# A decoder layer on one core: new instruction orders in the attention and state-space block, and three edits in the feed-forward

**Profiler page.** One profiled execution on the slowest core, in us unless ns is written; L12 is line 12 of the kernel. 1 busy time (PEld: TensorE's weight loads), 2 busy tenths in 40 slices (PEclk: granted clock), 3 DMA queues, 4 the chain that ended last, 5 costly groups with the idle time before them and its releaser, 6 DMA issues. The chain is left out here.

```text
span 1238.1 us, 16085 instructions
## 1 busy us (share of the span) xinstructions
PE 1053.4 (85%) x5753; PEld 719.5 (58%) x5753; DVE 941.6 (76%) x1163; ACT 628.0 (51%) x1295; POOL 389.2 (31%) x143
## 2 busy tenths in 40 slices
...
GB/s 227 16 45 91 82 59 91 48 1 100 139 104 53 96 44 15 104 144 80 52 96 43 35 85 119 76 167 151 128 2 59 78 1 102 1 93 8 37 32 34
DMA packets 39182, 90.96 MB, mean 73 GB/s; under 512 B 7049, under 2 KB 7325, under 8 KB 36290
## 3 DMA queue, kind: packets, MB, share of 16 engines
...
## 5 line engine op out<-in xcount | busy, mean ns | idle before, releaser
L1238 POOL TENSOR_TENSOR S<-du,Bbc 128x2048 f32<-128x2048 f32 x64 | 302.6, 4729 | 394.0 <-PE ps L759 329.6
L914 DVE TENSOR_TENSOR_SCAN S<-dA,S 128x1024 f32<-128x1024 f32 x128 | 292.4, 2316 | 11.7 <-POOL S L1238 8.3
L927 DVE SCALAR_TENSOR_TENSOR yT<-ps,CT,yT 128x512 f32<-128x512 f32 x240 | 168.2, 740 | 40.9 <-PE ps L759 39.6
L1143 ACT ACTIVATE dA<-dt,A_c 128x511 f32<-128x511 f32 x256 | 165.5, 713 | 47.5 <-DVE S L914 27.4
L759 PE MATMUL ps<-ident,S 128*128 128x128 f32 x1024 | 157.7, 300 | 31.5 <-DVE yT L927 27.7
L759 PEld LDWEIGHTS ps<-ident,S 128*128 128x128 f32 x1024 | 127.2, 154 | 76.8 <-issue 52.6
L905 DVE TENSOR_REDUCE nmax<-ps 128x2 f32<-128x256 f32 (+3 forms) x128 | 103.0, 816 | 77.3 <-PE ps L719 76.8
L1121 ACT ACTIVATE probs<-ps,nmax 128x128 f32<-128x128 f32 (+3 forms) x256 | 131.7, 522 | 59.0 <-DVE nmax L905 58.4
L1397 PE MATMUL ps<-xhi,whi 128*128 128x512 f32 x352 | 140.7, 400 | 3.3 <-issue 3.3
L1397 PE MATMUL ps<-xlo,whi 128*128 128x512 f32 x352 | 140.3, 398 | 0.0
L1131 ACT ACTIVATE PT<-ps 128x256 f32<-128x256 f32 (+3 forms) x128 | 89.4, 704 | 92.5 <-PE ps L728 68.7
(11 more groups left out here) (128 smaller groups left out, 1628.3 us busy)
## 6 DMA issues: line engine op xcount, KB each, us to landing
...
```

What stands on the lines that cost most here:

```text
L914: dve.tensor_tensor_scan(flat(S[:, G % SRING, c, :]), flat(dA[:, G % 2, c, :]), flat(S[:, G % SRING, c, :]), 0.0, ALU.mult, ALU.add).then_ ...
L927: dve.scalar_tensor_tensor(out=yT[:, t, :], in0=ps[:, 6 + t % 2, :], scalar=CT[b % 2][:, t, n:n + 1], in1=yT[:, t, :], op0=ALU.mult, op1=A ...
L1143: ins = act.activation(dA[:, G % 2, c, 1:], dt[b % 2][:, c, 1:], ACT.Exp, scale=A_c[:, c, n:n + 1])
L1238: pool.tensor_tensor(S[:, G % SRING, :, :], du[b % 2][:], Bbc[:, G % BRING, :].unsqueeze(1).broadcast_to([P, KC, SEQ]), ALU.mult).then_inc ...
```

**Old kernel.**

| what | us |
|---|---|
| time before, median of 3 runs (1238.44 to 1245.32) | 1239.28 |
| the profiled execution's own time | 1240.37 |
| its span in the trace | 1238.1 |
| TensorE, matmuls: busy (share of the span) | 1053.4 (85%) |
| VectorE: busy | 941.6 (76%) |
| ScalarE: busy | 628.0 (51%) |
| GpSimd: busy | 389.2 (31%) |
| mean granted TensorE clock (share of full) | 0.914 |

**Computes.**

```python
# x: (4, 512, 512), ctx_1024: (4, 512, 256)
x = x + attn(layernorm(x), Wq, bq, Wk, bk, Wv, bv, Wo, bo)   # 16 heads of 32, causal, ALiBi bias
x = x + xattn(ctx_1024, layernorm(x), ...)                   # state space, gated by silu of layernorm(x)
x = x + ffn(layernorm(x), ...)                               # 512 -> 1408 -> 512, integer weights

# xattn: 512 channels, 16 states
u  = silu(conv1d(in_proj_w @ ctx) + conv_b)                  # 4 taps
dt_low, B, C = split(x_proj_w @ u)
dt = softplus(dt_proj_w @ dt_low + dt_proj_b)
state = state * exp(dt * A) + (dt * u) * B                   # over 512 positions, for each of 16 states
y = (sum over states of state * C + D * u) * silu(z)

# ffn: W = (wq - 128) * scale, for gate, up and down
out = (silu(x @ Wg.T) * (x @ Wu.T)) @ Wd.T
```

**Change tried.** In the first block the lists OPENING, CYCLE and CLOSING hold the same steps in another order on every engine; the shortened diff shows OPENING whole, and of CYCLE, which is reordered throughout as CLOSING is, the transfer queue's list. In the feed-forward: the four column blocks of the first element are turned into four separate banks, and the first chunk's gate products wait for them one by one; ScalarE splits the first weight chunk ahead of these columns, and VectorE computes the scales ahead of splitting it; the branch tests the flag the other way round, so that the other form of the products stands first; and the last down products signal after each of four row tiles, which the tail waits for one by one.

```diff
--- before.py
+++ after.py
@@ -116,117 +116,115 @@
 OPENING = {
     "PE": """
         xin.0.0 xin.0.1 xin.1.0 xin.1.1 xin.2.0 xin.2.1 xin.3.0 xin.3.1 xdbl.0.0 xdbl.0.1 xdbl.0.2 xdbl.0.3 dt.0.0 CT.0.0 dt.1.0 dt.2.0 dt.3.0 xnT.0.0
-        xnT.1.0 xnT.2.0 xnT.3.0 q.0.0 q.0.1 q.0.2 q.0.3 k.0.0 k.0.1 k.0.2 k.0.3 q.1.0 q.1.1 turn_state.0.0 q.1.2 q.1.3 turn_state.0.1 k.1.0 k.1.1
-        k.1.2 k.1.3 v.0.0 v.0.1 turn_state.1.0 turn_state.1.1 v.0.2 v.0.3 v.1.0 v.1.1 v.1.2 v.1.3 v.2.0 v.2.1 v.2.2 v.2.3 v.3.0 v.3.1 v.3.2 v.3.3
+        xnT.1.0 xnT.2.0 xnT.3.0 q.0.0 q.0.1 q.0.2 q.0.3 k.0.0 k.0.1 k.0.2 k.0.3 q.1.0 q.1.1 q.1.2 q.1.3 k.1.0 k.1.1 k.1.2 k.1.3 turn_state.0.0
+        turn_state.0.1 v.0.0 v.0.1 v.0.2 turn_state.1.0 turn_state.1.1 v.0.3 v.1.0 v.1.1 v.1.2 v.1.3 v.2.0 v.2.1 v.2.2 v.2.3 v.3.0 v.3.1 v.3.2 v.3.3
         turn_state.2.0""",
     "DVE": """
-        conv.0.1 conv.0.2 conv_end.0 conv.1.1 conv.1.2 conv.2.1 conv_end.1 conv.2.2 conv.3.1 conv.3.2 conv_end.2 u.0 u.1 u.2 conv_end.3 u.3 CT_out.0
-        near.0 near.1 near.2 near.3 mask.0 stats1.0 stats1.1 sum.0 stats1.2 mask.1 sum.1 stats1.3 mask.2 mask.3 du.0 sum.2 sum.3 du.1 var1.0 du.2 du.3
-        scan.0.0 scan.0.1 scan.1.0 add_state.0.0 scan.1.1 add_state.0.1 add_state.1.0 split_lo.0 scan.2.0 add_state.1.1 scan.2.1 scan.3.0
+        conv.0.1 conv.0.2 conv.1.1 conv_end.0 conv.1.2 conv.2.1 conv_end.1 conv.2.2 u.0 conv.3.1 conv.3.2 conv_end.2 conv_end.3 u.1 u.2 u.3 CT_out.0
+        stats1.0 stats1.1 near.0 near.1 stats1.2 stats1.3 var1.0 near.2 near.3 mask.0 mask.1 mask.2 mask.3 sum.0 sum.1 sum.2 sum.3 du.0 du.1 du.2 du.3
+        scan.0.0 scan.0.1 scan.1.0 split_lo.0 add_state.0.0 scan.1.1 add_state.0.1 add_state.1.0 add_state.1.1 scan.2.0 scan.2.1 scan.3.0
         add_state.2.0""",
     "ACT": """
-        tap.0 tap.1 tap.2 tap.3 tanh.0 tanh.1 tanh.2 tanh.3 xdbl_out.0 dt_out.0 dt_out.1 dt_out.2 dt_out.3 exp.0 exp.1 exp.2 exp.3 ln.0 decay.0.0
-        decay.0.1 rows1.0 rows1.1 rows1.2 rows1.3 xnT_out.0 xnT_out.1 xnT_out.2 decay.1.0 xnT_out.3 q_out.0 k_out.0 decay.1.1 split_hi.0 q_out.1
-        k_out.1 v_out.0 decay.2.0 decay.2.1 decay.3.0 decay.3.1 v_out.1 v_out.2 v_out.3 decay.4.0""",
+        tap.0 tap.1 tap.2 tanh.0 tap.3 tanh.1 tanh.2 tanh.3 xdbl_out.0 dt_out.0 dt_out.1 exp.0 exp.1 dt_out.2 dt_out.3 exp.2 exp.3 ln.0 rows1.0
+        rows1.1 rows1.2 rows1.3 xnT_out.0 xnT_out.1 xnT_out.2 decay.0.0 decay.0.1 decay.1.0 xnT_out.3 q_out.0 k_out.0 split_hi.0 decay.1.1 decay.2.0
+        decay.2.1 q_out.1 decay.3.0 decay.3.1 k_out.1 v_out.0 v_out.1 v_out.2 v_out.3 decay.4.0""",
     "POOL": """
-        less.0 more.0 less.1 less.2 less.3 more.1 more.2 more.3 rstd1.0 product.0 product.1 product.2 product.3""",
+        rstd1.0 less.0 less.1 less.2 less.3 more.0 more.1 more.2 more.3 product.0 product.1 product.2 product.3""",
     "SP": """
-        store_b.0 load_b.0 load_b.1 load_b.2 load_b.3 stack1.0 load_b.4 stack0.0 load_b.5""",
+        store_b.0 load_b.0 load_b.1 load_b.2 load_b.3 load_b.4 load_b.5 stack1.0 stack0.0""",
...
     "SP": """
-        load_ctx+.0 stack0.1 stack1.1 load_wo.0 load_b.6 load_b.7 load_b.8 load_b.9 load_b.10 stack0.2 stack1.2 store_b+.0 load_b.11 load_b.12
-        load_b.13 stack0.3 load_b.14 load_b.15 stack1.3 load_x+.0 load_b+.0 load_wv+.0 load_b+.1 load_b+.2 load_b+.3 load_b+.4 stack1+.0 stack0+.0
-        store_x2.0 load_b+.5 load_res+.0""",
+        load_b.6 load_b.7 load_wo.0 load_ctx+.0 stack0.1 stack1.1 load_b.8 load_b.9 stack0.2 stack1.2 load_b.10 load_b.11 load_b.12 load_b.13 stack0.3
+        stack1.3 store_b+.0 load_b.14 load_b.15 load_x+.0 load_b+.0 load_b+.1 load_b+.2 load_b+.3 load_wv+.0 stack1+.0 stack0+.0 store_x2.0 load_b+.4
+        load_b+.5 load_res+.0""",
...
@@ -1305,7 +1303,8 @@
     gate_filled, up_filled = sig("gate_filled", MC), sig("up_filled", MC)
     gate_tanh, gate_done = sig("gate_tanh", MC), sig("gate_done", MC)
     h_done, hhi_done, hlo_done = sig("h_done", MC), sig("hhi_done", MC), sig("hlo_done", MC)
-    down_done = sig("down_done", MC)
+
+    down_done, out_filled = sig("down_done", MC - 1), sig("out_filled", TT)
     scaled, y_out = sig("scaled", TT), sig("y_out", TT)
     most_done, flag_turned, flag_done = sem("most_done"), sem("flag_turned"), sem("flag_done")
     out_stored = [sig(f"out_stored{s}", 32) for s in range(2)]
@@ -1321,6 +1320,10 @@
 
     def up_bank(m):
         return ps[:, 5 + 2 * (m % 2), :]
+
+    def turned_bank(f, k):
+
+        return ps[:, (4, 6, 7, 5)[k] if isinstance(f, int) and f == 0 else 6 + k % 2, :]
 
     CONSTANTS = ((sg_c, sg_d), (su_c, su_d), (sd_b, sd_d.partition_broadcast(P)))
     ALL_CONST = 16 * len(CONSTANTS)
@@ -1377,10 +1380,10 @@
                 pe.wait_ge(h_done.sem, h_done.at(f - 1, MC - 1))
             for k in range(KC):
 
-                if k >= 2:
+                if k >= 2 and not (isinstance(f, int) and f == 0):
                     pe.wait_ge(xlo_done.sem, xlo_done.at(f, k - 1))
                 for t in range(TT):
-                    mm = pe.transpose(cut(ps[:, 6 + k % 2, :], t), cut(xl[:, t, :], k), ident[:])
+                    mm = pe.transpose(cut(turned_bank(f, k), t), cut(xl[:, t, :], k), ident[:])
                 mm.then_inc(turned.sem, 1)
 
         def products(o, lhs, rhs, low, first, last):
@@ -1405,12 +1408,17 @@
             for t in range(TT):
                 mm = products(ps[:, t, :], [(cut(hhi[:, m % 2, :], t), cut(hlo[:, m % 2, :], t))],
                               [(whi[:, m, 2, :], wlo[:, m, 2, :])], (True, wlow), m == 0, m == MC - 1)
-            mm.then_inc(down_done.sem, 1)
+                if m == MC - 1:
+                    mm.then_inc(out_filled.sem, 1)
+            if m < MC - 1:
+                mm.then_inc(down_done.sem, 1)
 
         def sequence(f, nf, wlow):
 
             cols = [(xhi[:, k, :], xlo[:, k, :]) for k in range(KC)]
-            pe.wait_ge(xlo_done.sem, xlo_done.at(f, KC))
+            first = isinstance(f, int) and f == 0
+            if not first:
+                pe.wait_ge(xlo_done.sem, xlo_done.at(f, KC))
             for m in range(MC):
                 if isinstance(f, int) and f == 0:
 
@@ -1419,8 +1427,16 @@
                     pe.wait_ge(gate_done.sem, gate_done.at(f, m - 1))
                 elif m == 0:
                     gate_done.before(pe, f, MC)
-                products(gate_bank(m), [(cut(whi[:, m, 0, :], k), cut(wlo[:, m, 0, :], k)) for k in range(KC)], cols,
-                         (wlow, True), True, True).then_inc(gate_filled.sem, 1)
+                if first and m == 0:
+
+                    for k in range(KC):
+                        pe.wait_ge(xlo_done.sem, xlo_done.at(f, k + 1))
+                        mm = products(gate_bank(m), [(cut(whi[:, m, 0, :], k), cut(wlo[:, m, 0, :], k))], cols[k:k + 1],
+                                      (wlow, True), k == 0, k == KC - 1)
+                    mm.then_inc(gate_filled.sem, 1)
+                else:
+                    products(gate_bank(m), [(cut(whi[:, m, 0, :], k), cut(wlo[:, m, 0, :], k)) for k in range(KC)], cols,
+                             (wlow, True), True, True).then_inc(gate_filled.sem, 1)
                 if m >= 2:
                     pe.wait_ge(h_done.sem, h_done.at(f, m - 1))
                 elif m == 0:
@@ -1441,15 +1457,15 @@
 
 
         pe.wait_ge(most_done, 1)
-        pe.transpose(ps[0:1, 4, 0:P], most[:], ident[:]).then_inc(flag_turned, 1)
+        pe.transpose(ps[0:1, 0, 0:P], most[:], ident[:]).then_inc(flag_turned, 1)
         columns_of(0)
         pe.wait_ge(flag_done, 2)
         any_low = pe.value_load(flag[0:1, 0:1], min_val=0, max_val=1)
 
-        with pe.If(any_low > 0):
+        with pe.If(any_low < 1):
+            sequences(False)
+        with pe.Else():
             sequences(True)
-        with pe.Else():
-            sequences(False)
 
     @block.vector
     def _(dve):
@@ -1482,7 +1498,7 @@
         def split_columns(f):
             for k in range(KC):
                 dve.wait_ge(xhi_done.sem, xhi_done.at(f, k + 1))
-                dve.tensor_tensor(r(xlo[:, k, :]), ps[:, 6 + k % 2, :], xhi[:, k, :], ALU.subtract).then_inc(xlo_done.sem, 1)
+                dve.tensor_tensor(r(xlo[:, k, :]), turned_bank(f, k), xhi[:, k, :], ALU.subtract).then_inc(xlo_done.sem, 1)
 
         def split_weights(m):
             dve.wait_ge(whi_done, m + 1)
@@ -1499,16 +1515,16 @@
 
             if m >= 2:
                 dve.wait_ge(down_done.sem, down_done.at(f, m - 1))
-            else:
-                down_done.before(dve, f, MC - 1 + m)
+            elif m == 0:
+                out_filled.before(dve, f, TT)
             dve.tensor_copy(r(hhi[:, m % 2, :]), h[:]).then_inc(hhi_done.sem, 1)
             dve.wait_ge(hhi_done.sem, hhi_done.at(f, m + 1))
             dve.tensor_tensor(r(hlo[:, m % 2, :]), h[:], hhi[:, m % 2, :], ALU.subtract).then_inc(hlo_done.sem, 1)
 
         def tail(f):
-            dve.wait_ge(down_done.sem, down_done.at(f, MC))
```

(60 more changed lines are left out.)

62 lines of the change are left out of this document (28 added, 34 removed).

**Estimate beforehand.** The prediction took no single engine as the limit in the opening, where TensorE idles, and TensorE from then on. Opening 8, cycles and closing 3 and feed-forward 4 sum to 15 us: 1239.3 becomes about 1224 us, range 1205 to 1240.

**After the run.** Faster: a run takes 3.5% less time than it did.

With the change the kernel takes 1197.43 us (median of 4 runs, 1196.67 to 1200.13), beside 1241.31 us for the kernel before in the same comparison: a ratio of 0.9648, with a 95% interval of 0.9614 to 0.9683. The two traced executions, 1238.1 and 1197.8 us long, differ by 40.3 us: that of before lies 1 us under its median, that of after 3 us over its own.

A forecast was written before the change was run, and what follows sets the result against it.

The forecast's parts named there:

- the term for the remade cycles and closing: In the first block's CYCLE and CLOSING lists: same instructions in another order, given 3 us with a wide margin.
- TensorE as the limit from the opening on: After the opening's idle stretch TensorE sets the pace: 19.16 of 20 us busy, later 47.52 of 50.
- The opening: First block's start: earlier statistics, turns and projections let rows be normalized at about 40 us; 8 us kept as gain.
- The attention: After the opening: attention may start 10 to 14 us earlier, as projections move into TensorE's idle stretch.
- The scans: After the opening: the scans wait for the softplus chain and so gain only 2 to 3 us.
- The feed-forward: Feed-forward: earlier first product, last tail released per row tile and inner tails, together about 4 us.
- a wait of 3.30 us on TensorE: Feed-forward's first product waits behind bank reuse and the branch; four banks and the turned branch should take 2 us of it.
- the tail: Feed-forward's last tail: released per row tile, its VectorE work starts about 1.4 us sooner, of an idle of 2.22 us.
- The way to slower: Repeated cycles: a long scan or blocked queue ahead of a maximum or stacking move loses 8 us each, giving about 1248 us.

**Why the prediction was wrong.**

**The main cause.** The kernel became 44 us faster, and about 23 us of that come from the new order of the last batch element and of what prepares the feed-forward's weights beside it, the CLOSING lists: with these alone the kernel took 1219.32 us beside 1243.26 us, a ratio of 0.9813. (Here and below a gain in us of a run is that of its ratio.) Two orders had to change there together. The old lists of the compute engines let the attention pipeline run empty. At the place that was tried, a score stood on TensorE behind a denominator that waited for a scan on VectorE, and its maximum stood on VectorE behind a split and two adds; put back into the new lists, this place stretched one step from 6.4 to 16.2 us and the last element by 5.1 us. The other places weren't put back one by one, so how they share the rest stays open. And the old transfer queue had the feed-forward's weights behind stacking moves that wait for scores, while GpSimd wanted these weights ahead of the next state's product. With the compute engines' lists new and the queue's old, GpSimd waited 32.4 us for weights and the kernel was only 8 us faster than before; with the queue's list new as well the wait was 9.9 us and the kernel 21 us faster. The queue's and GpSimd's lists without the compute engines' made it 8 us slower. The gain is in what VectorE no longer waits: its idle time in the last element's part fell from 64.2 to 26.5 us, with the same 165 instructions.

**The step that failed** is the term for the remade cycles and closing. The prediction gave both 3 us, since they hold the same instructions as before. That was mis-sized by a factor of nine or so: from the third element's first maximum to the last residual add, the traces show 27.7 us, about 24.5 of them with the new CLOSING alone. What bounds an engine in order isn't only what it has to do, and the profile showed this beforehand: VectorE had 64.2 us of idle time in the last element's part, 42.9 us of it waiting for scores. The prediction took TensorE as the limit from the opening on, from windows that end at 150 us. In the last element TensorE was busy for 157.08 of 206.80 us (76%) and VectorE for 69%, where the three parts before it had 89% and 86 to 88%. A stretch in which no engine is full is where a new order has something to win; the prediction looked at the opening and the feed-forward, where it could name an edit, and took the rest as neutral. For the first two cycles that was nearly right: 433.34 us after, 433.45 us before, and 435.3 to 436.7 us in the seven other executions with the old cycles. The last 3 us of the 27.7 lie where the third cycle meets the closing. With the old cycles and the new compute lists of CLOSING, GpSimd's product started just ahead of the scan that precedes the last element's first maximum, the scan took 6.26 us instead of 2.28, and the third cycle took 219.5 us, in five traces alike. In the kernel after, this scan ran ahead of the product in 2.28 us, and the cycle took 216.2 us. The new cycles weren't run alone, so this is read from the traces.

**The opening** was predicted to give 8 us. The mechanism was right: the norm's statistics went into VectorE's idle time and cost nothing, and the rows were normalized at 40.06 instead of 57.86 us. The attention was to start 10 to 14 us earlier. From the softplus' logarithm to the first attention maximum the kernel before took 61.3 us and the kernel after 55.3 us, 6.0 less; eight traced executions with the old opening lie between 59.8 and 61.3. The missing part is seen in the trace: ScalarE has three decays, which wait for the softplus until 54.06 us, ahead of the fourth copy of the turned rows, so TensorE stops for 8.66 us in the middle of its first projection. The new opening wasn't run alone, nor with the decays moved, so this part rests on the traces. The scans were to gain 2 to 3 us and gained 1.3 (62.33 to 61.05 us). So the term came out close to its 8 us partly by luck: about half of the lead that was expected, and nearly all of it kept, where the prediction had some of it lost in the cycles.

**The feed-forward** was predicted to give 4 us and gave 6: with its edits alone the kernel took 1235.64 us beside 1243.26, a ratio of 0.995 (3 to 9 us). The first product comes 3.38 us after the reduction of the squares instead of 8.15, so 4.8 us were won there, where the prediction gave 2 of a wait of 3.30 us on TensorE: more than that wait as a whole, as what comes ahead of it became shorter too. Its products also came mostly 0.23 to 0.34 us after each other from the first on, where they had been 0.43 us apart until 971.2 us, for the first 4 us, at a granted clock of 0.50 against 0.98 now. After the first long pause of the products, at 940.10 us against 978.50 before, 4.3 us of the lead were left, so the closer spacing did not add to it. The wait of 3.30 us has no releaser in the trace, and the four banks, the early first weights and the turned branch weren't tried one by one, so their shares stay open. At the tail the prediction had 1.4 us for the earlier start; its first wait fell from 2.22 to 0.89 us, so 1.3.

**The way to slower** that was named, a cycle order that puts a scan or a blocked queue ahead of a maximum or a stacking move, is the right mechanism with the wrong sign. It was in the old closing, where a maximum stood behind adds and the weights behind stacking moves, and the change took it out.

The terms together: 6 for the opening, 27.7 for the third cycle and the closing, 6.2 for the feed-forward and 0.5 between them make 40.4, and with 0.2 us lost at the start and 0.1 won in the first two cycles the 40.3 us between the two traces. The 3.6 us that are left to the 44 us of the medians are within the scatter of single executions: those with the same old opening reached the logarithm between 35.92 and 39.7 us, and those with the same old cycles differ by 3.3 us in the first two. Whether the new cycles win some of it stays open.
